# Passes over rows: SyncE fetches one tile in 48 by one-row transfers, with landings handed on two groups ahead

**Profiler page.** How to read it: one execution, slowest core, us unless ns; L and a number is a source line. 1 busy time by engine, 2 the same in 40 slices (tenths; PEclk the granted TensorE clock), 3 DMA queues, 4 the chain that set the end, 5 groups by cost and what they waited for, 6 DMA issues and landing times. The chain is left out here.

```text
span 11311.9 us, 80457 instructions
## 1 busy us (share of the span) xinstructions
PE 4272.0 (38%) x19462; PEld 2951.7 (26%) x19462; DVE 3426.1 (30%) x7384; ACT 3212.1 (28%) x7261; POOL 8218.0 (73%) x8365
## 2 busy tenths in 40 slices
PE   1222222342222223223333433333354433344687
PEld 0111111121111112111111333333354333333576
DVE  4000001110001112000000422222235677777898
ACT  3333333343333334333333300000021111111465
POOL 5777777757777775777777677777766777777676
PEclk5555555565555556555555655566665555555799
DMA  4222222222222223222222222221214555555453
GB/s 104 79 79 79 79 79 79 75 87 79 79 79 79 79 79 101 79 79 79 79 79 79 62 53 53 53 53 53 53 47 136 159 159 165 164 166 168 148 170 134
DMA packets 676194, 1069.57 MB, mean 95 GB/s; under 512 B 150850, under 2 KB 518729, under 8 KB 648857
## 3 DMA queue, kind: packets, MB, share of 16 engines
q0 software_dynamic: 329072, 676.05, 22.9%
q10 hardware_dynamic: 247712, 225.10, 6.1%
q1 hardware_dynamic: 98985, 163.50, 4.4%
HBM read 904.63 MB, written 161.05 MB: 94 GB/s over the span
## 5 line engine op out<-in xcount | busy, mean ns | idle before, releaser
L448 POOL DMA_INDIRECT big<-table_parts,tile_cols x4689 | 4436.4, 946 | 1591.0 <-issue 1427.4
L601 PE MATMUL psum<-big 128*128 x4992 | 1723.0, 505 | 4113.0 <-SPq L457 3659.4
L601 PEld LDWEIGHTS psum<-big 128*128 128x128 bf16 x4992 | 672.0, 141 | 5094.2 <-issue 2874.0
L448 POOL DMA_INDIRECT big<-ptable,tile_cols x1563 | 1500.8, 960 | 498.4 <-issue 476.0
L448 POOL DMA_INDIRECT big<-table,tile_cols x1563 | 1480.1, 947 | 478.5 <-issue 476.0
L556 ACT ACTIVATE big<-big,ones 128x2048 bf16<-128x2048 bf16 x312 | 624.4, 2001 | 3689.3 <-PE psum L601 2458.7
L549 ACT ACTIVATE big<-iota_col,dl_tab 128x128 bf16<-128x128 f32 x4992 | 1490.6, 387 | 33.4 <-PEq L725 12.9
L1612 PE MATMUL psum<-acc,big 128*128 x3328 | 784.5, 418 | 1211.2 <-DVE big L1588 1199.1
L578 DVE TENSOR_REDUCE acc<-psum 128x128 f32<-128x384 f32 (+1 forms) x196 | 109.7, 560 | 3635.1 <-PE psum L604 1820.3
L673 PE MATMUL psum<-big 128*128 x3328 | 752.8, 419 | 1194.1 <-SPq L457 740.7
L1612 PEld LDWEIGHTS psum<-acc,big 128*128 128x128 f32 x3328 | 700.8, 315 | 1294.7 <-issue 1294.3
(11 more groups left out here) (299 smaller groups left out, 4284.9 us busy)
## 6 DMA issues: line engine op xcount, KB each, us to landing
big<-dl_rows ACTq DMA_DIRECT2D x104, 1024.0 KB
zrows<-big ACTq DMA_DIRECT2D x104, 1024.0 KB, 5.5
big<-zrows SPq DMA_DIRECT2D x104, 1024.0 KB, 4.9
big<-table_parts,tile_cols POOLq DMA_INDIRECT x4689
table_parts<-big SPq DMA_DIRECT2D x42, 672.0 KB, 3.5
big<-table,tile_cols POOLq DMA_INDIRECT x1563
big<-ptable,tile_cols POOLq DMA_INDIRECT x1563
ptable<-big SPq DMA_DIRECT2D x14, 455.0 KB, 4.1
```

The source lines that it names most:

```text
L448: pool.indirect_dma_start(out=slots[:, t % (groups * GT), 0:width], out_offset=None, in_=tab, in_offset=bass.IndirectOffsetOnAxis(ap=idx_t ...
L601: last = nc.tensor.matmul(held, m, rows_t, start=False, stop=False, skip_group_check=True)
```

**Starting point.**

- time, median of 3 runs: 11310.89 us (11306.09 to 11317.72)
- the profiled execution: time, span: 11313.72 us, 11311.9 us
- GpSimd busy: 8218.0 us, 73%
- TensorE matmul busy: 4272.0 us, 38%
- VectorE, ScalarE busy: 3426.1 us (30%), 3212.1 us (28%)
- software-generated DMA queue (the gathers): 676.05 MB, 22.9% of 16 engines' span
- two hardware-generated DMA queues: 225.10 and 163.50 MB, 6.1% and 4.4%
- gathers of the part passes start: from 266.9 to 6315.9 us
- gathers of the weighted pass start: from 6439.8 to 8395.0 us
- gathers of the last pass start: from 8545.2 to 10521.1 us

**Reference program.**

```python
def _segment_sum(src, seg, n):
    return jax.ops.segment_sum(src, seg, n)

# layer 0, twice (W1 and W2), plus a loop on every node
norm = (dinv[s] * dinv[d])[:, None]
msg = h[s] * norm
out = jax.ops.segment_sum(msg, d, num_segments=n_nodes)
# layer 1
neigh_sum = jax.ops.segment_sum(features[src], dst, num_segments=N)
# layer 2
norm = dinv_sqrt[row] * w * dinv_sqrt[col]
out = jax.ops.segment_sum(x_lin[row] * norm[:, None], col, num_segments=N)
# layer 3
hihj = jnp.concatenate([x[src], x[dst]], axis=-1)
a = we / sum_w_exp[dst]
z = _silu(_bn(jnp.einsum('ed,hdk->ehk', hihj, Wg) + bg, g_gamma, g_beta))
h = jax.ops.segment_sum((a[:, :, None] * z).reshape(E, -1), dst, num_segments=N)
```

**Patch.** In the first four passes the last tile of groups 8, 14, 20, ... 188 (31 tiles in each pass) is no longer gathered by GpSimd. SyncE fetches it, one transfer for each of its 128 rows, in six portions of 21 or 22 rows, each after one of the six hand-overs that come before. The row numbers stand in a small table in SBUF, multiplied in the setup by the bytes of a row of either kind of table, and are loaded into registers 32 at a time. `LEAD` goes from 4 to 2. Two waits of the setup share a semaphore now, which frees one.

```diff
-LEAD = 4
+LEAD = 2
+SIDE_FIRST, SIDE_EVERY = 8, 6
+SIDE_LOAD = 32
...
+    SIDE = list(range(SIDE_FIRST, TGROUPS - RGROUPS + LEAD + 1, SIDE_EVERY))
+    SIDE_SPAN = SIDE_EVERY * GT * P
+    SIDE_BASE = (SIDE_FIRST + 1) * GT * P - SIDE_SPAN
+    assert SIDE_FIRST == RGROUPS and RGROUPS - SIDE_EVERY == LEAD and SIDE_BASE + len(SIDE) * SIDE_SPAN <= E
...
+        side_tab = sb("side_numbers", [64 + len(SIDE), P], i32)
+        side_of = [side_tab[64 * k:64 * k + len(SIDE), :] for k in range(2)]
...
+        s_side = sem("side_rows")
 
         def tiles_of(g):
             return min(GT, NT - g * GT)
 
+        def has_side(no, g):
+
+            return no < PASSES - 1 and g in SIDE
+
         def landed_count(no, g):
 
-            whole = sum(tiles_of(k) for k in range(g % RGROUPS, TGROUPS, RGROUPS))
-            return 16 * (no * whole + sum(tiles_of(k) for k in range(g % RGROUPS, g + 1, RGROUPS)))
+            return 16 * sum(tiles_of(k) - has_side(n, k) for n in range(no + 1)
+                            for k in range(g % RGROUPS, g + 1 if n == no else TGROUPS, RGROUPS))
 
         def gather_tiles(pool, no, tab, slots, groups, width):
 
@@ -443,17 +455,20 @@
             for g in range(TGROUPS):
                 if g >= groups:
                     pool.wait_ge(s_free, freed + g - groups + 1)
-                for k in range(tiles_of(g)):
+                for k in range(tiles_of(g) - has_side(no, g)):
                     t = g * GT + k
                     pool.indirect_dma_start(
                         out=slots[:, t % (groups * GT), 0:width], out_offset=None, in_=tab,
                         in_offset=bass.IndirectOffsetOnAxis(ap=idx_tab[:, t // P, t % P:t % P + 1], axis=0),
                     ).then_inc(gathered[g % RGROUPS], 16)
 
-        def relay_rows(sp, no, groups, lead, s_done, done0):
+        def relay_rows(sp, no, groups, lead, s_done, done0, fetch_side=None):
 
             def landed(g):
                 sp.wait_ge(gathered[g % RGROUPS], landed_count(no, g))
+                if has_side(no, g):
+                    sp.wait_ge(s_side, 16 * P)
+                    sp.sem_clear(s_side)
                 sp.sem_inc(s_landed[no], 1)
 
             for g in range(lead):
@@ -466,6 +481,31 @@
                         releases = table_values(sp, RELEASE, g, 4, NI)
                     sp.wait_ge(s_done, releases[g % 4] + done0)
                     sp.sem_inc(s_free, 1)
+                    if fetch_side:
+                        fetch_side(sp, g)
+
+        def side_rows(no, tab, slots, width, kind, row_bytes):
+
+            flat, size = tab.rearrange("n f -> (n f)").unsqueeze(0), row_bytes // width
+
+            numbers = []
+
+            def fetch(sp, g):
+                k, j = g // SIDE_EVERY, g % SIDE_EVERY
+                if k >= len(SIDE):
+                    return
+                t = SIDE[k] * GT + GT - 1
+                for e in range(j * P // SIDE_EVERY, (j + 1) * P // SIDE_EVERY):
+                    if e % SIDE_LOAD == 0:
+                        numbers.clear()
+                        words = [nc.alloc_registers(f"side{no}_{k}_{e + i}", engines=[SP]) for i in range(SIDE_LOAD)]
+                        nc.regs_load(words, side_of[kind][k:k + 1, e:e + SIDE_LOAD])
+                        numbers.extend(nc.snap(word, engines=[SP], donate=True, min_val=0, max_val=(N - 1) * row_bytes,
+                                               guaranteed_mod_val=0, out_of_modulus=row_bytes) for word in words)
+                    at = numbers[e % SIDE_LOAD] // size
+                    sp.dma_start(slots[e:e + 1, t % RSLOTS, 0:width], flat[:, bass.ds(at, width)]).then_inc(s_side, 16)
+
+            return fetch
...
-                    relay_rows(sp, no, RGROUPS, LEAD, s_prod, items0)
+                    relay_rows(sp, no, RGROUPS, LEAD, s_prod, items0, side_rows(no, table16, ring16, NPARTS * F, 0, 2 * NPARTS * F))
...
-                    relay_rows(sp, no, RGROUPS, LEAD, s_prod, items0)
+                    relay_rows(sp, no, RGROUPS, LEAD, s_prod, items0, side_rows(no, table, ring32, F, 1, 4 * F))
...
+                side_src = src[SIDE_BASE:SIDE_BASE + len(SIDE) * SIDE_SPAN].rearrange("(k s) -> k s", s=SIDE_SPAN)[:, SIDE_SPAN - P:]
+                for to in side_of:
+                    sp.dma_start(to, side_src).then_inc(s_last, 16)
...
-                dve.wait_ge(s_last, 32)
-                step = Steps(dve, s_dve, 0, 3)
+                dve.wait_ge(s_last, 64)
+                nc.vector.tensor_scalar(side_of[0], side_of[0], 2 * NPARTS * F, None, ALU.mult)
+                step = Steps(dve, s_dve, 0, 4)
+                step(nc.vector.tensor_scalar(side_of[1], side_of[1], 4 * F, None, ALU.mult))
```

More of the change, by code:

```diff
@@ L58, in gnn_kernel @@
     ALU, ACT, AX = mybir.AluOpType, mybir.ActivationFunctionType, mybir.AxisListType
-    DVE, PE = mybir.EngineType.DVE, mybir.EngineType.PE
+    DVE, PE, SP = mybir.EngineType.DVE, mybir.EngineType.PE, mybir.EngineType.SP
     N, E = x.shape[0], src.shape[0]
@@ L273, in gnn_kernel @@
         s_dve, s_cnt, s_wt, s_wrows, s_bias = (sem(n) for n in (
-            "setup_dve", "degree_rooted", "weights_transposed", "weights_copied", "biases"))
+            "setup_dve", "degree_rooted", "weights_transposed", "weights_copied", "biases_and_steps"))
         s_cmp, s_counted, s_starts, s_degrees, s_idx, s_conv, s_low, s_in, s_ptr, s_item = (sem(n) for n in (
@@ L280, in gnn_kernel @@
         s_dlrow, s_tr, s_kept, s_dlkept = (sem(n) for n in ("dl_row", "transposed", "weights_kept", "dl_kept"))
-        s_steps = sem("step_table")
         s_dlout = [sem(f"dl_out{h}") for h in range(2)]
@@ L824, in _ @@
                 sp.dma_start(SUM_AT[:, 0:NI], sum_t[:, 0:P]).then_inc(s_win, 16)
-                sp.dma_start(STEP_AT[:, 0:NI], step_t[:, 0:P]).then_inc(s_steps, 16)
+                sp.dma_start(STEP_AT[:, 0:NI], step_t[:, 0:P]).then_inc(s_bias, 16)
                 sp.wait_ge(s_added, PSLOTS)
@@ L834, in _ @@
                     parts.store(sp, c, c % 4)
-                sp.wait_ge(s_steps, 16)
+                sp.wait_ge(s_bias, 64)
                 sp.dma_start(STEPS[:, 0:M_STEPS].bitcast(i16), STEP_AT[:, M_GROUP:M_GROUP * M_STEPS + 1:M_GROUP]).then_inc(s_win, 16)
-                sp.wait_ge(s_bias, 48)
                 sp.wait_ge(s_win, 13 * 16)
@@ L909, in _ @@
                         ln.relu(act, t - 1, (t - 1) % 2)
-                act.wait_ge(s_dve, 15)
+                act.wait_ge(s_dve, 16)
                 nc.scalar.activation(deg_r, deg, ACT.Sqrt).then_inc(s_cnt, 1)
@@ L946, in _ @@
                 dve.wait_ge(s_starts, 1)
-                step = Steps(dve, s_dve, 3, 10)
+                step = Steps(dve, s_dve, 4, 10)
                 step(nc.vector.tensor_tensor(bound[:, 0:NW], bank[5][:, 0:NW], wplus1[:, 0:NW], ALU.add))
@@ L1030, in _ @@
                         keep_dl(t - 2)
-                step = Steps(dve, s_dve, 3 + 10, 3)
+                step = Steps(dve, s_dve, 4 + 10, 3)
                 dve.wait_ge(s_degrees, 1)
@@ L1058, in _ @@
                 last.then_inc(s_counted, 1)
-                pe.wait_ge(s_dve, 3)
+                pe.wait_ge(s_dve, 4)
                 nc.tensor.matmul(bank[5][:, 0:NW], first, tile_cnt[:, 1:NW + 1], start=True, stop=True).then_inc(s_starts, 1)
```

**After the run.** Run time went down by 1.3%.

The kernel after took 11160.8 us (median of 4 runs, 11159.11 to 11161.85) where the kernel before took 11311.01 us: a ratio of 0.9865, 95% interval 0.9853 to 0.9877. The difference of the medians is 150 us, that of the two profiled spans 11311.9 - 11157.3 = 154.6 us.

The account below looks back on a forecast made before the run. GpSimd's issue of gathers was taken to bound the first four passes: from 11,311 us, 124 x 1.25 = 155 us saved and about 10 us given back make 11,166 us, range 11,140 to 11,800.

Parts of the forecast that it names:

- What bounds the passes: First four passes: GpSimd's issue of gathers is the limit, 1.25 us a tile; 124 tiles fewer save 155 us.
- What comes back: Two loads and a few vector operations in the setup, plus contention with 15,872 small transfers, return about 10 us.
- Whether SyncE keeps up: On SyncE, four loads, last landing, hand-over and 128 fetches of about 0.33 us fit narrowly into 58.8 us.
- The fused register step: SyncE's register work for a fetch's address: a 74 ns step in the table stores, expected to fall away.
- The way to the other side: On SyncE, all three register steps stay: fetch 0.43 us, tile 69 us, about 12,400 us; chance of slower 0.32.

**Why the prediction was right.**

**What bounds the passes.** I read GpSimd's issue of gathers, 946 ns and 0.30 us to the next, as the limit of the first four passes, with no wait of its own. That is the main cause of the outcome: 124 gathers of 1.25 us less are 155 us, and the kernel became 150 us faster (11311.01 to 11160.8 us). In the trace the three part passes became 38.6, 38.9 and 38.1 us shorter, where 31 gathers make 38.8 us, and the weighted pass 34.5 us. Three runs show that it is the number of gathers: with 64 tiles taken away instead of 124 the kernel became 81 us faster, 1.26 us a tile; with the 124 tiles neither gathered nor fetched it took 11155.71 us; and with only the hand-over moved from four groups ahead to two it took 11310.53 us, as before.

**What comes back.** I allowed 10 us for the setup and for 15,872 small transfers among the gathers. The forecast of 11,166 us was 5 us high for that. The run with the tiles left out has a ratio of 0.9864 to the kernel before, against 0.9865 with the fetches, each within 0.0015, so the cost itself is not resolved; about 4 us of it can be seen in the weighted pass, where gathers ran 7.9 us too long in sum, against 4.2 us in the kernel before and 3.2 us with the tiles left out.

**Whether SyncE keeps up.** This was the step on which all hung. I had a fetched tile at 8.7 us for four loads of 32 numbers, 3 us for the landing of the last row, 2 us for hand-overs and 128 fetches of 0.33 us: 55.9 of 58.8 us. It took 54.3 us: 8.5, 1.3, about 3.2, and 128 x 0.323 = 41.3 us. SyncE waits 4.5 us a tile for gathers, so it has 8% in hand. The fused register step fell away, because the numbers in the table are ready byte offsets; a move of 29 ns is all that is recorded between two transfers of 225 ns. That the transfer would cost what a single fixed one had cost SyncE (250 ns), and not the 383 ns of the table stores whose address came from a register, I had taken without a reason. It came out so, and this part was luck: 0.13 us more on 128 fetches would have made the tile 71 us, past the edge even without the fused step.

**The way to the other side.** I gave 0.32 to the case that three register steps stay before each transfer, a fetch takes 0.43 us and SyncE sets the pace, at about 12,400 us. The case as I priced it was not run: with plain row numbers in the table only one step came back, a fused one of 37 ns. That alone made the interval of fetches 0.408 instead of 0.318 us and the kernel 11,897 us, 5% slower than before. With one tile in 40 instead of one in 48 it took 11,816 us. In both, GpSimd waited for slots that SyncE gave back late, 77.8 and 72.4 us in a stretch of 600 us, which it never does inside a pass of the kernel after. So the edge is real, and near. One thing my price lacked: it charged every late microsecond, while the ring of eight groups, released two groups behind the landing, takes up some 40 us of delay in each pass before GpSimd notices. For the tile in 40 that gives 4 x (37 x 5.7 - 40) = 684 us of waiting, and the trace has 664 us; for the plain row numbers 4 x (31 x 7.0 - 40) = 708 us, and the trace has 709 us.

**What the prediction did not see.** Short of the edge there is a small loss before SyncE sets any pace. With 16 loads of 8 numbers a tile SyncE had no wait for gathers left and GpSimd no wait for slots, yet the kernel took 11173.62 us, 13 us more than with 4 loads of 32. The trace has two reasons. Gathers turned long: 67 that ran over a memset of VectorE instead of 11, and the excess of all long ones rose from 11.1 to 23.6 us. And the third pass ended late: its last matmul started 11.1 us behind its last gather instead of 5.8 us, and the fourth pass began 4 us later for it. In the kernel after, 124 of 196 memsets start within 0.25 us behind the start of a gather, a place where they do little harm; with loads of 8 numbers it is 33, fewer than the 39 of an even spread. Since only SyncE's loads were changed, its lost waiting time is what set them adrift; the steps in between, over the hand-overs and TensorE, are argued.

**What to carry to other kernels.**

When one engine issues work at a fixed price per item and does nothing else, each item given to an idle queue is worth that price (1.21 to 1.26 us of 1.25 us here), until the helper's own cycle is full; count the helper's cycle in single register steps, because 0.09 us in a step done 128 times moved this kernel from 1.3% faster to 5% slower. The helper's table should hold the number in the form in which the address wants it. Leave the helper some waiting time: the slots of a ring take up a delay within a pass, but a late hand-over costs at the pass's end, and it can shift the other engines' work to where it holds up the bottleneck.

**What the runs showed of the hardware.**

- SyncE issues a transfer of one row, 768 or 512 bytes, in 225 ns with the address from a register (250 ns for one fixed transfer, 383 ns for the stores of the table), and one every 0.318 us in a row of eight, 0.323 us in the mean of 600 us. With 15,872 of them beside 6,128 gathers, a gather took 946 ns as before in the part passes; in the weighted pass the long ones ran 7.9 instead of 4.2 us too long in sum. The Trainium skill, in "DMA: Bandwidth & Descriptors", the section on latency and other measured facts, has a small transfer go no faster than a round trip to HBM of some 800 ns; the trace agrees that the landing is slower than the issue, with 1.3 us of waiting after the last of 128, and that this delay is paid once for 128 in flight.
- Loading registers from the table of row numbers in SBUF took SyncE 0.80 us for 8 words, 1.25 us for 16 and 2.12 us for 32 (medians): about 0.35 us and 0.055 us a word. This does not carry over to every load: one of four words from another table took 0.86 us in the kernel before and 1.03 us in the kernel after.
- A gather's issue by GpSimd ran up to 0.5 us too long when it started during a memset of a PSUM bank by VectorE or the addition of two operands in SBUF right behind it, and each such gather ended 0.81 to 0.83 us after the addition did; with either of the two replaced or gone the long ones over a memset fell from 71 to 0 and to 16, the 16 with another operation on operands in SBUF behind the memset. The Trainium skill, in "SBUF — State Buffer", the section on who interferes with whom, says that an operation of VectorE with at most one input in SBUF and outside the faster modes does not contend with GpSimd, and that one with two inputs in SBUF contends with a GpSimd instruction that reads SBUF. It infers that such an addition does not stall GpSimd's making of descriptors. The traces agree with the first (with the additions left out no gather over a memset of the first or third pass was long) and with the wait for an addition; the inference does not hold here, where a gather, which reads its row numbers from SBUF, ended a fixed time after the addition.
- The plain duration of a gather's issue differed between executions: a median of 946 or 947 ns in most traces, 949 ns in the two traces of the kernels without the additions, taken where the kernel before took 11339.64 us and not 11311. If that kernel's gathers were as slow there, 3 ns on 7,800 gathers would be 23 us of these 29; no trace of it was taken there.
